# First attention of a four-layer kernel: Q and K projected for two heads at once and laid out by DMAs; one copy moved in the rotary projections

## The chip, the cores and the metric

The kernel runs on one core of a Trainium2 chip. The metric is the device time of one execution in microseconds (us). The kernel before takes 2742.26 us, the median of 3 runs from 2741.52 to 2743.34 us.

## What is computed

Four layers run one after the other on `x` (8 batches of 512 rows of 256), each added to `x` behind a layer norm: a causal cross attention with 16 heads of 64 whose inputs and weights are rounded to fp8, a quantized feed-forward, a cross attention with heads of 16, and a block of rotary self attention with a mixture of experts. The change touches the first attention and one copy in the rotary projections. Of the reference, the first attention is

```python
q = jnp.einsum('bpm,hmd->bphd', fp8_round(query_input), fp8_round(W_Q)) + b_Q
k = jnp.einsum('bpm,hmd->bphd', fp8_round(key_input), fp8_round(W_K)) + b_K
v = jnp.einsum('bpm,hmd->bphd', fp8_round(value_input), fp8_round(W_V)) + b_V
scores = jnp.einsum('bqhd,bkhd->bhqk', q, k) / attn_scale
scores = jnp.where(causal[None, None], scores, jnp.float32(IGNORE))
pattern = jax.nn.softmax(scores, axis=-1)
z = jnp.einsum('bkhd,bhqk->bqhd', v, pattern)
out = jnp.einsum('bqhd,hdm->bqm', z, W_O) + b_O
```

and of the self attention, where `_rotate_half(x)` is `[-x2, x1]` of the two halves of a head,

```python
q = q * cos + _rotate_half(q) * sin
k = k * cos + _rotate_half(k) * sin
```

## The kernel before

**First attention** (`phase_l0_attention`, from L188). 8 batches times 16 heads make 128 heads, n = 0 to 127. Scores need more precision than one fp32r product gives, so Q and K are split in a high part (the value rounded to fp32r) and a low part (what is left). One product then makes high Q with high K and low Q with high K at once: `Q1` holds a head's high Q in partitions 0 to 63 and its low Q in 64 to 127, and `K1` holds high K twice. A second product of `Q1` with `K2` (low K in partitions 0 to 63, zeros below) adds high Q with low K. To get a head's 64 rows in both halves of the partitions, the weights `wq` and `wk` hold each head's 64 columns twice (`double`, L606 to L610), so a projection of one head fills 128 partitions with two equal halves.

There is one loop over steps n from -3 to 131, and each engine has its own program of it, written out by hand; semaphores tie them. In step n, with LEAD = 3, the engines do the following, in this order:

- TensorE (PE): the K projection of head n+2 (L681, 2 matmuls of 512 columns), the scores of head n+1 (L700 and the mask L702, three sets: query block 3, block 2, blocks 0 and 1), the Q projection of head n+3 (L671, 2 matmuls), in even steps the product of V with the probabilities of the pair of heads that was finished (L729), in steps h = n mod 16 = 1, 3, 9, 11 a part of the output projection (L741), a V projection (L659) in eight of the 16 steps (seven of them 7, 8, 10, 12, 13, 14 and 15 for the next batch, one in step 0), the transposes of head n's probabilities (L716), and in steps 6 and 11 the transposes of the next context and x.
- VectorE (DVE): a copy of head n-1's transposed probabilities (L468), low K of head n+2 (L489), the row maxima of head n+1 (L459), low Q of head n+3 (L482), the reciprocals of the sums (L476) and one scaling (L497), the addition of an output part (L506), and one stage of the next batch's fp8 rounding and layer norm in each of steps 0 to 6 and 8 to 10.
- ScalarE (ACT): high K (L580), the large copy of transposed probabilities (L588), high Q (L573), the exponentials (L565), in even steps the copy of z (L596), and copies of V, context and x.
- GpSimd (POOL): scaling of three of the four probability blocks (L349).
- SyncE (SP): loads only. `x[i]` and the context of batch i are loaded in a loop in which each context load waits for `ctxb_ready`, so that the loads of later batches stand behind it.

Q and K share one PSUM bank (MISC). The K projection waits for low Q (`q_lo`), the next Q projection for high and low K (`k_hi`, `k_lo`). The score banks have one buffer: each set of head n+1 waits for the exponentials of the same set of head n. The product with V waits for both copies of transposed probabilities of both its heads (`taken_013` from ACT, `taken_2` from DVE).

Before the steps, DVE rounds the three weight tensors through `stages`, and ACT doubles `wq` and `wk` (L609).

**Rotary projections** (`phase_rotary_projections`, from L1744). Per batch PE transposes the normed x (L158), ACT copies it to `xT` (L1862), PE projects K (L1836), Q (L1844) and V (L1849); DVE turns K (L1912 to L1916) and Q (L1925 to L1929) and makes the low parts; ACT makes the high parts (L1869, L1877). ACT's program per batch is: copy to `xT`, high K, copy of V, high Q. DVE is one batch ahead with the norm: the normed x of batch i+1 is ready and transposed before high Q of batch i is made.

Of the kernel before, what the change touches and what calls it, by code (L numbers as in the profile page):

```python
# [16 lines left out]
P = 128  # L17
# [170 lines left out]
def phase_l0_attention(nc, X, consts, wts_ld, x, ctx, W_Q, W_K, W_V, W_O, b_Q, b_K, b_V, b_O):  # L188
# [7 lines left out]
    with ExitStack() as stack:  # L196
        def sb(name, shape, dt=F32):
# [11 lines left out]
        bq, bk, bv = sb("bq", [P, H]), sb("bk", [P, H]), sb("bv", [P, NPAIR])  # L209
# [10 lines left out]
        V = sb("V", [P, 2, TT, H * DH0])  # L220
        Q1, K1, K2 = (sb(n, [P, SLOTS, S], F32R) for n in ("Q1", "K1", "K2"))
# [6 lines left out]
        stages = sb("stage", [P, WN])[:, :], probs[:, :, :].rearrange("p s n -> p (s n)")[:, 0:WN]  # L228
# [4 lines left out]
        size_ready, wts_ready, doubled, tables_ready = (  # L233
            sem(n) for n in ("size_ready", "wts_ready", "doubled", "tables_ready"))
# [8 lines left out]
        k_psum, k_hi, k_lo = sem("k_psum"), sem("k_hi"), sem("k_lo")  # L243
        rows_psum, max_ready, exp_ready = sem("rows_psum"), sem("max_ready"), sem("exp_ready")
# [13 lines left out]
        def is_head(n):  # L258
            return 0 <= n < N

        def pair_of(n):

            return n // 2 - 1 if n % 2 == 0 and 2 <= n <= N else None

# [29 lines left out]
        def _(sp):  # L294
# [10 lines left out]
            for i in range(1, B):  # L305
                sp.dma_start(rows_of(X, i, 0, TT).rearrange("p (t d) -> p t d", t=TT),
                             x[i].rearrange("(t p) d -> p t d", p=P)).then_inc(x_ld[i], 16)

                sp.wait_ge(ctxb_ready, i)
                sp.dma_start(ctx_in[:, :].rearrange("p (t d) -> p t d", t=TT),  # L310
                             ctx[i].rearrange("(t p) d -> p t d", p=P)).then_inc(ctx_ld, 16)
            sp.wait_ge(ctx_ld, 16 * B)

        @block.gpsimd
        def _(pool):
            with nc.allow_non_contiguous_dma(reason="biases of 1024 values, once"):
                for half in range(2):
                    for b_sb, b_in in ((bq, b_Q), (bk, b_K)):
                        pool.dma_start(b_sb[half * DH0:(half + 1) * DH0, :],
                                       b_in.rearrange("h d -> d h")).then_inc(wts_ld, 16)  # L320
                for e in range(2):
                    pool.dma_start(bv[e * DH0:(e + 1) * DH0, :], b_V.rearrange("(g e) d -> e d g", e=2)[e]
                                   ).then_inc(wts_ld, 16)
# [41 lines left out]
        def _(dve):  # L365
# [65 lines left out]
            for n, w in enumerate((wv, wq, wk)):  # L431
                dve.wait_ge(stage_ld[n % 2], 32 * (n // 2 + 1))
                src = [a for a in (stages[n % 2], t8[:, :], h8[:, :], mag, big[:, :], m16[:, :])]
                if n:
                    src = [a.rearrange("p (c h d) -> p (c h) d", c=DC, h=H) for a in src]
                    dst = w[:, :, :, 0, :].rearrange("p c h d -> p (c h) d")
                else:
                    dst = w[:, :, :].rearrange("p c n -> p (c n)")
# [39 lines left out]
            def q_part(m):  # L478

                dve.wait_ge(q_hi, m + 1)  # L480
                lo = Q1[DH0:P, m % SLOTS, :]
                dve.scalar_tensor_tensor(out=lo, in0=ps[DH0:P, MISC:MISC + S], scalar=bq[DH0:P, m % H:m % H + 1],  # L482
                                         in1=lo.bitcast(F32), op0=ALU.add, op1=ALU.subtract).then_inc(q_lo, 1)

            def k_part(m):
                dve.wait_ge(k_hi, m + 1)
                if m >= SLOTS:
                    dve.wait_ge(rows_psum, ALL_SETS * (m - SLOTS + 1))
                dve.scalar_tensor_tensor(out=K2[0:DH0, m % SLOTS, :], in0=ps[0:DH0, MISC:MISC + S],  # L489
                                         scalar=bk[0:DH0, m % H:m % H + 1], in1=K1[0:DH0, m % SLOTS, :].bitcast(F32),  # L490
                                         op0=ALU.add, op1=ALU.subtract).then_inc(k_lo, 1)
# [17 lines left out]
            for n, i, h in steps(-LEAD):  # L509
                if is_head(n - 1):  # L510
                    take_turned(n - 1)
                if is_head(n + LEAD - 1) and n > -LEAD:
                    k_part(n + LEAD - 1)
                if is_head(n + 1):
                    row_max(n + 1)
                if is_head(n + LEAD):
                    q_part(n + LEAD)
                if is_head(n + 1):
# [3 lines left out]
                    invert_sums(n + 1, 2)  # L522
                for place in (FIRST, SECOND):
# [6 lines left out]
        def _(act):  # L530

            def copy_x(i):
                act.wait_ge(turned_x, i + 1)
                if i >= 2:
                    act.wait_ge(q_psum, H * (i - 1))
# [4 lines left out]
            def copy_ctx(i):  # L540
                act.wait_ge(turned_ctx, i + 1)
                if i >= 2:
                    act.wait_ge(k_psum, H * (i - 1))
# [25 lines left out]
            def q_part(m):  # L569
                act.wait_ge(q_psum, m + 1)  # L570
                if m >= SLOTS:
                    act.wait_ge(rows_psum, ALL_SETS * (m - SLOTS + 1))
                act.activation(Q1[:, m % SLOTS, :], ps[:, MISC:MISC + S], ACT.Identity, bias=bq[:, m % H:m % H + 1]  # L573
                               ).then_inc(q_hi, 1)

            def k_part(m):
                act.wait_ge(k_psum, m + 1)
                if m >= SLOTS:
                    act.wait_ge(k_lo, m - SLOTS + 1)
# [2168 lines left out]
```

## Time and profile before

| | |
|---|---|
| median of 3 runs | 2742.26 us |
| the profiled execution | 2746.45 us, span of its instructions 2744.8 us |
| busy over the span | PE 86%, weight loads 58%, DVE 71%, ACT 58%, POOL 34% |
| first attention | from the start to about 906 us; its steps run from 51.7 us |
| rotary projections | about 1580 to 1759 us |
| mean granted clock of TensorE | 0.941 |

Busy shares over the whole span mix stages with different limits, so the stages of the change are read by themselves. A few matmul records are missing in the trace (of 256 matmuls on L671, 225 are there), so PE's busy time is a little low, and a "wait" can start at a missing record. In the timeline, starts of instructions are more reliable than their ends: instructions of one engine overlap by their start-up and drain.

### The profile page before, as it was taken

Reading aid. Unit: us, or ns where it says so; the run is one execution under the profiler, and the core shown is the slowest. Engines: PE = TensorE matmul, PEld = TensorE weight load, DVE = VectorE, ACT = ScalarE, POOL = GpSimd, SP = SyncE. Lnnn points to the kernel's source line nnn. Section 1 sums busy time; section 2 is a strip of 40 time slices with the busy share of each in tenths; the row PEclk is TensorE's granted clock in tenths of the full one; section 3 lists DMA queues with packets and bytes.
Section 4 is the critical chain, followed back from the end, with each engine's and each line's share of the span. In section 5 each row is a group of like instructions: output and inputs, shape, how many; then the busy total and the mean of one; then the engine's idle time right before and its main releaser. Section 6 shows DMA issues by size and latency. Waiting matters only on the chain. (4 is left out here: it accounts for less than half of the span.)

```text
span 2744.8 us, 46182 instructions
## 1 busy us (share of the span) xinstructions
PE 2361.9 (86%) x15767; PEld 1587.3 (58%) x15845; DVE 1940.9 (71%) x3658; ACT 1581.5 (58%) x2855; POOL 925.2 (34%) x1003
## 2 busy tenths in 40 slices
PE   2899999999999587699999666699999579999998
PEld 1676676776677355333333233355555458888886
DVE  6877877877877488688888456577776356666664
ACT  3777777777777143377777411176666245454443
POOL 3544445454544111111111111113333334444453
PEclk8999999999999899699999878799999679999999
DMA  4000000000000477433333012322221335454542
GB/s 102 16 1 16 17 1 16 16 1 9 1 1 1 127 245 237 142 94 100 115 94 96 22 48 71 100 73 75 67 75 38 93 126 155 146 147 139 151 141 56
DMA packets 178455, 217.83 MB, mean 79 GB/s; under 512 B 45343, under 2 KB 123424, under 8 KB 178240
## 3 DMA queue, kind: packets, MB, share of 16 engines
q1 hardware_dynamic: 162560, 181.16, 21.6%
q0 software_dynamic: 15680, 33.88, 5.1%
q8 instruction: 125, 2.05, 0.3%
q14 instruction: 90, 0.74, 0.1%
HBM read 156.16 MB, written 64.55 MB: 80 GB/s over the span
## 5 line engine op out<-in xcount | busy, mean ns | idle before, releaser
L349 POOL TENSOR_SCALAR l_row_probs<-l_row_probs,l_sums_inv 128x384 f32<-128x384 f32 (+2 forms) x384 | 374.1, 990 | 462.6 <-DVE l_sums_inv L476 462.6
L1090 DVE TENSOR_REDUCE l_maxes<-l_ps 128x2 fp32r<-128x1024 f32 x256 | 311.3, 1222 | 64.7 <-PE l_ps L968 61.1
L1143 ACT ACTIVATE l_probs<-l_ps 128x1024 f32<-128x1024 f32 x256 | 258.1, 1022 | 91.8 <-PE l_ps L1007 91.4
L565 ACT ACTIVATE l_row_probs<-l_ps,l_minus_max 128x512 f32<-128x512 f32 (+3 forms) x512 | 262.2, 530 | 0.9 <-DVE l_minus_max L459 0.9
L1090 DVE TENSOR_REDUCE sa_maxes<-sa_ps 128x2 fp32r<-128x1024 f32 (+3 forms) x256 | 204.0, 820 | 80.8 <-PE sa_ps L976 80.8
L700 PE MATMUL l_ps<-l_K,l_Q 128*128 128x256 f32 (+2 forms) x1024 | 253.2, 367 | 0.1
L459 DVE TENSOR_REDUCE l_minus_max<-l_ps 128x1 f32<-128x512 f32 (+3 forms) x512 | 213.3, 473 | 0.2 <-PE l_ps L702 0.2
L1143 ACT ACTIVATE sa_probs<-sa_ps 128x1024 f32<-128x1024 f32 (+1 forms) x192 | 165.8, 878 | 82.7 <-PE sa_ps L1016 82.7
L700 PEld LDWEIGHTS l_ps<-l_K,l_Q 128*128 128x128 f32 x1024 | 164.4, 190 | 24.8 <-issue 0.3
L716 PE MATMUL l_ps<-ident,l_row_probs 128*128 128x128 f32 x1280 | 164.3, 275 | 1.7 <-POOL l_row_probs L349 1.4
L2552 ACT ACTIVATE X<-ex_ps 128x512 f32<-128x512 f32 x114 | 68.3, 599 | 165.3 <-PE ex_ps L2494 165.3
L716 PEld LDWEIGHTS l_ps<-ident,l_row_probs 128*128 128x128 f32 x1280 | 142.4, 140 | 22.5 <-issue 11.1
L2620 DVE TENSOR_TENSOR X<-X,ex_ps 128x512 f32<-128x512 f32 x114 | 78.3, 687 | 106.5 <-ACT X L2552 106.5
L489 DVE SCALAR_TENSOR_TENSOR l_K<-l_ps,l_bk,l_K 64x512 fp32r<-64x512 f32 x128 | 95.0, 742 | 82.7 <-ACT l_K L580 82.2
L729 PE MATMUL l_ps<-l_probs,l_V 128*64 128x512 f32 (+3 forms) x1024 | 151.9, 439 | 1.0 <-ACT l_probs L588 0.9
L2441 POOL DMA_INDIRECT out_dram<-X,rt_put x76 | 83.0, 1092 | 190.7 <-DVE X L2605 171.6
L1036 PE MATMUL l_ps<-l_probs,l_V 128*32 128x512 f32 x1024 | 136.6, 607 | 11.6 <-ACT l_probs L1143 10.5
L2494 PE MATMUL ex_ps<-ex_x_hi,ex_w_hi 128*128 128x512 f32 x456 | 144.6, 399 | 0.9 <-ACT ex_x_hi L2540 0.9
L2494 PE MATMUL ex_ps<-ex_x_lo,ex_w_hi 128*128 128x512 f32 x456 | 144.1, 398 | 0.0
L2494 PE MATMUL ex_ps<-ex_x_hi,ex_w_lo 128*128 128x512 f32 x456 | 144.0, 397 | 0.0
L573 ACT ACTIVATE l_Q<-l_ps,l_bq 128x512 fp32r<-128x512 f32 x128 | 88.1, 688 | 96.7 <-PE l_ps L671 96.7
L2508 PE MATMUL ex_ps<-ex_w_hi,ex_h_hi 128*128 128x256 f32 x456 | 130.5, 286 | 6.3 <-DVE X L2605 4.8
(367 smaller groups left out, 5795.7 us busy)
## 6 DMA issues: line engine op xcount, KB each, us to landing
ex_raw<-in_L_ffn_w_dram SPq DMA_DIRECT2D x171, 256.0 KB, 3.6
l_QS<-l_q SPq DMA_DIRECT2D x192, 64.0 KB, 2.2
l_KS<-l_k SPq DMA_DIRECT2D x192, 64.0 KB, 2.2
sa_QS<-sa_q SPq DMA_DIRECT2D x192, 64.0 KB, 2.2
l_v<-kv_V SPq DMA_DIRECT2D x8, 1024.0 KB, 6.8
l_V<-l_v SPq DMA_DIRECT2D x32, 256.0 KB, 2.6
sa_KS<-sa_k SPq DMA_DIRECT2D x192, 32.0 KB, 1.8
X<-in_x_dram SPq DMA_DIRECT2D x8, 512.0 KB, 5.2
```

The costliest lines, as they stand in the source:

```text
L349: pool.tensor_scalar(part, part, sums_inv[:, n % 2, qt:qt + 1], None, ALU.mult).then_inc(scaled, 1)
L459: ins = dve.tensor_reduce(minus_max[:, n % 2, qt:qt + 1], ps[:, at:at + (qt + 1) * P], AX, ALU.max, negate=True)
L489: dve.scalar_tensor_tensor(out=K2[0:DH0, m % SLOTS, :], in0=ps[0:DH0, MISC:MISC + S], scalar=bk[0:DH0, m % H:m % H + 1], in1=K1[0:DH0, m % ...
L565: act.activation(row_probs[:, n % 2, to:to + w], ps[:, at:at + w], ACT.Exp, bias=minus_max[:, n % 2, qt:qt + 1], accum_out=sums[:, n % 2, ...
L700: pe.matmul(ps[:, at:at + made], Q1[:, s, qt * P:(qt + 1) * P], keys[:, s, 0:made], start=first, stop=False)
L716: mm = pe.transpose(ps[:, to:to + P], row_probs[:, n % 2, at:at + P], ident[:, :])
L729: mm = pe.matmul(ps[e * DH0:(e + 1) * DH0, OUT + kb * P:OUT + S], V[:, i % 2, kb, m % H * DH0:(m % H + 1) * DH0], probs[:, m % SLOTS, COLS ...
L1036: mm = pe.matmul(ps[32 * j:32 * j + 32, self.OUT + q0:self.OUT + S], self.V[:, g % GROUPS, kb, j % self.kv_group, :], self.probs[:, (2 * g ...
L1090: dve.tensor_reduce(self.maxes[:, n % 3, slot:slot + HALF + 1:HALF], ps[:, to:to + 2 * BANK].rearrange("p (e m) -> p e m", e=2)[:, :, off: ...
L1143: act.activation(self.probs[:, n % 4, :, to:to + w], ps[:, at:at + 2 * BANK].rearrange("p (e m) -> p e m", e=2)[:, :, 0:w], ACT.Exp, scale ...
L2494: mm = pe.matmul(dst, w[:, slot, at + c * 256 + u * P:at + c * 256 + (u + 1) * P], x[:, j % 2, c * ROWS:(c + 1) * ROWS], start=(k == 0), s ...
L2508: mm = pe.matmul(ps[:, OUT + t * D:OUT + (t + 1) * D], hh[:, m % 2, t * P:(t + 1) * P], w[:, slot, at:at + D], start=(n == 0 and k == 0 an ...
```

## The change

Q and K are projected for two heads (a pair) at once, with weights that are no longer doubled: partitions 0 to 63 hold the even head, 64 to 127 the odd one. This happens in every second step (n odd, pair (n+3)/2). ACT makes `Q_hi` and `K_hi` of the pair, DVE `Q_lo` of the pair and, with one instruction for each head, low K into `K2`. SP lays the parts out with 8 DMAs per pair within SBUF, each 64 partitions of 2 KB: high Q and low Q of each head into the halves of `Q1`, high K twice into `K1`. The second score product takes `Q_hi` of the pair instead of `Q1`. The order of a step changes: PE projects Q ahead of the scores and K behind them; ACT makes high Q first, then copies transposed probabilities, then makes high K; DVE makes low Q ahead of the row maxima and low K behind the reciprocals. SP issues all loads of x at the start. In the rotary projections ACT copies x of batch i+1 to `xT` ahead of high Q of batch i.

The diff, cut to its core:

```diff
-        wq = sb("wq", [P, DC, H, 2, DH0], BF16)
-        wk = sb("wk", [P, DC, H, 2, DH0], BF16)
-        wv = sb("wv", [P, DC, H * DH0], BF16)
+        wq, wk, wv = (sb(n, [P, DC, H * DH0], BF16) for n in ("wq", "wk", "wv"))
...
+        Q_hi, Q_lo, K_hi = (sb(n, [P, 2, S], F32R) for n in ("Q_hi", "Q_lo", "K_hi"))
...
+        def projected_in(n):
+            return (n + LEAD) // 2 if (n + LEAD) % 2 == 0 and n + LEAD < N else None
...
+            def spread(to, rows, pair, src, signal):
+                for m in (2 * pair, 2 * pair + 1):
+                    sp.dma_start(to[rows, m % SLOTS, :].bitcast(F32), src[half_of(m), pair % 2, :].bitcast(F32)
+                                 ).then_inc(signal[pair % 2], 16)
+            load_ctx(1)
+            for n, i, h in steps(-LEAD):
+                pair = projected_in(n)
+                if pair is not None:
+                    sp.wait_ge(q_hi, pair + 1)
+                    if pair >= 2:
+                        sp.wait_ge(rows_psum, ALL_SETS * (2 * pair - 2))
+                    spread(Q1, slice(0, DH0), pair, Q_hi, q_put)
+                    sp.wait_ge(q_lo, pair + 1)
+                    spread(Q1, slice(DH0, P), pair, Q_lo, q_put)
+                    sp.wait_ge(k_hi, pair + 1)
+                    spread(K1, slice(0, DH0), pair, K_hi, k_put)
+                    spread(K1, slice(DH0, P), pair, K_hi, k_put)
+                if n >= 0 and h == 8 and i + 2 < B:
+                    load_ctx(i + 2)
...
 (DVE)
+            def k_part(pair):
+                dve.wait_ge(k_hi, pair + 1)
+                if pair >= 2:
+                    dve.wait_ge(rows_psum, ALL_SETS * (2 * pair - 2))
+                for m in (2 * pair, 2 * pair + 1):
+                    half = half_of(m)
+                    dve.scalar_tensor_tensor(out=K2[half, m % SLOTS, :], in0=ps[half, MISC:MISC + S],
...
             for n, i, h in steps(-LEAD):
                 if is_head(n - 1):
                     take_turned(n - 1)
-                if is_head(n + LEAD - 1) and n > -LEAD:
-                    k_part(n + LEAD - 1)
+                if projected_in(n) is not None:
+                    q_part(projected_in(n))
                 if is_head(n + 1):
                     row_max(n + 1)
-                if is_head(n + LEAD):
-                    q_part(n + LEAD)
                 if is_head(n + 1):
                     invert_sums(n + 1, 0)
                     scale_last(n + 1)
                     invert_sums(n + 1, 1)
                     invert_sums(n + 1, 2)
+                if projected_in(n) is not None:
+                    k_part(projected_in(n))
...
 (ACT)
-            def double(n):
...
             for n, i, h in steps(-LEAD):
-                if is_head(n + LEAD - 1) and n > -LEAD:
-                    k_part(n + LEAD - 1)
+                if projected_in(n) is not None:
+                    q_part(projected_in(n))
                 if is_head(n - 1):
                     take_turned(n - 1)
-                if is_head(n + LEAD):
-                    q_part(n + LEAD)
+                if projected_in(n) is not None:
+                    k_part(projected_in(n))
...
 (PE)
             def score_rows(n):
-                pe.wait_ge(q_lo, n + 1)
+                pair = n // 2
+                pe.wait_ge(q_put[pair % 2], 64 * (pair // 2 + 1))
+                pe.wait_ge(k_put[pair % 2], 64 * (pair // 2 + 1))
                 pe.wait_ge(k_lo, n + 1)
...
-                        for keys, first in ((K1, True), (K2, False)):
-                            pe.matmul(ps[:, at:at + made], Q1[:, s, qt * P:(qt + 1) * P], keys[:, s, 0:made],
-                                      start=first, stop=False)
+                        pe.matmul(ps[:, at:at + made], Q1[:, s, qt * P:(qt + 1) * P], K1[:, s, 0:made],
+                                  start=True, stop=False)
+                        pe.matmul(ps[:, at:at + made], Q_hi[:, pair % 2, qt * P:(qt + 1) * P], K2[:, s, 0:made],
+                                  start=False, stop=False)
...
-            pe.wait_ge(doubled, 2)
+            pe.wait_ge(wts_ready, 2)
...
             for n, i, h in steps(-LEAD):
-                if is_head(n + LEAD - 1) and n > -LEAD:
-                    project_k(n + LEAD - 1)
+                if projected_in(n) is not None:
+                    project_q(projected_in(n))
                 if is_head(n + 1):
                     score_rows(n + 1)
-                if is_head(n + LEAD):
-                    project_q(n + LEAD)
+                if projected_in(n) is not None:
+                    project_k(projected_in(n))
...
 (rotary projections, ACT)
+                if has_next:
+                    copy_x(i + 1)
                 act.wait_ge(q_ready, nth(i, q_ready, 1))
                 act.activation(q_hi[:, :], q_cos[:, :], ACT.Copy).then_inc(hi_ready, 1)
+            copy_x(0)
+            pipeline(act, B, body)
```

## Rows read from the trace of the kernel before

**Rows 1.** 100 us: busy PE, PEld, DVE, ACT, POOL (count); clock, DMA share, GB/s.

```profile
300.00:400.00 100.00, 92.84 (x604) 69.28 (x613) 79.34 (x192) 75.74 (x185) 49.49 (x53) 1.00 0.04 12
```

**Rows 2.** Waits of PE from 60 to 890 us: us in total, times, longest.

```profile
PE l_ps L671 <- DVE l_K L489: 37.4, 48, 1.8
PE l_ps L681 <- DVE l_Q L482: 14.4, 34, 1.6
```

**Rows 3.** Grouped by line, 60 to 890 us: a DVE instruction on 128 partitions.

```profile
L506 DVE TENSOR_TENSOR X<-X,l_ps 128x512 f32<-128x512 f32 x30 | 20.6, 688 | 15.9 <-PE l_ps L741 15.9
```

**Rows 4.** Timeline of steps 7, 8 and 9 of a batch: start, us, engine, line.

```profile
217.11 0.59 PE L671 MATMUL l_ps<-l_xnT,l_wq 128*128 128x512 bf16 x2 [0.45 <-DVE l_K L489]
...
217.74 0.69 ACT L573 ACTIVATE l_Q<-l_ps,l_bq 128x512 fp32r<-128x512 f32 x1 [0.64 <-PE l_ps L671]
...
218.33 0.68 ACT L565 ACTIVATE l_row_probs<-l_ps,l_minus_max 128x512 f32<-128x512 f32 x1
...
218.59 0.76 DVE L482 SCALAR_TENSOR_TENSOR l_Q<-l_ps,l_bq,l_Q 64x512 fp32r<-64x512 f32 x1
...
219.40 0.60 PE L681 MATMUL l_ps<-l_ctxT,l_wk 128*128 128x512 bf16 x2 [0.18 <-DVE l_Q L482]
...
220.69 0.42 DVE L468 COPY l_probs<-l_ps 128x256 f32<-128x256 f32 x1
...
221.57 0.74 DVE L489 SCALAR_TENSOR_TENSOR l_K<-l_ps,l_bk,l_K 64x512 fp32r<-64x512 f32 x1 [0.45 <-ACT l_K L580]
...
222.46 0.59 PE L671 MATMUL l_ps<-l_xnT,l_wq 128*128 128x512 bf16 x2 [0.76 <-DVE l_K L489]
...
222.98 2.38 PE L729 MATMUL l_ps<-l_probs,l_V 128*64 128x512 f32 x16
...
225.28 1.31 PE L716 MATMUL l_ps<-ident,l_row_probs 128*128 128x128 f32 x10
...
229.19 0.59 PE L671 MATMUL l_ps<-l_xnT,l_wq 128*128 128x512 bf16 x2
229.62 3.62 PE L741 MATMUL l_ps<-l_wo,l_zT 128*128 128x256 f32 x16
```

**Rows 5.** Timeline at the end of a step 5: the longest stage of the next context.

```profile
207.38 1.31 DVE L392 COPY_PREDICATED l_ctxb<-l_m,l_big 128x1024 bf16<-128x1024 uint16 x1
```

**Rows 6.** Timeline of the start: the second doubling of weights and the first Q projection.

```profile
49.76 1.91 ACT L609 ACTIVATE l_wk<-l_wk 128x2048 bf16<-128x2048 bf16 x1 [4.68 <-DVEq L447]
...
51.72 1.03 PE L671 MATMUL l_ps<-l_xnT,l_wq 128*128 128x512 bf16 x2 [12.85 <-ACT l_wk L609]
```

**Rows 7.** DMAs: SP's time for six issues; issues with KB each and us to landing.

```profile
1114.85 3.90 SPq L924 DMA_DIRECT2D l_QS<-l_q  x6
...
l_QS<-l_q SPq DMA_DIRECT2D x192, 64.0 KB, 2.2
...
l_V<-l_v SPq DMA_DIRECT2D x32, 256.0 KB, 2.6
...
l_q<-kv_q_lo SPq DMA_DIRECT2D x8, 512.0 KB, 8.2
```

**Rows 8.** A wait of DVE in the rotary projections, all 8 batches.

```profile
DVE rp_k_cos L1912 <- PE rp_ps L1836: 34.4, 8, 8.0
```

**Rows 9.** Timeline of the rotary projections, from one batch to the next.

```profile
1647.95 1.09 PE L158 MATMUL rp_ps<-ident,rp_xn 128*128 128x128 f32 x8 [0.68 <-DVE rp_xn L1232]
...
1651.48 1.06 ACT L1877 ACTIVATE rp_q_hi<-rp_q_cos 128x1024 fp32r<-128x1024 f32 x1 [3.73 <-DVE rp_q_cos L1929]
1652.44 1.25 ACT L1862 ACTIVATE rp_xT<-rp_ps,rp_gain 128x512 f32<-128x512 f32 x2
...
1653.74 2.82 PE L1836 MATMUL rp_ps<-rp_xT,rp_wk 128*64 128x512 f32 x3 [4.71 <-ACT rp_xT L1862]
```

**Rows 10.** Busy time and granted clock of two stretches of the rotary projections.

```profile
1632.97:1637.00 4.03, 4.02 (x5) 1.21 (x6) 1.75 (x9) 0.00 (x0) 1.26 (x2) 0.53 0.93 322
...
1649.00:1653.70 4.70, 0.03 (x1) 0.00 (x0) 3.43 (x3) 2.21 (x3) 0.00 (x0) 0.65 0.00 0
```

More of the change, by code:

```diff
@@ L243, in phase_l0_attention @@
         k_psum, k_hi, k_lo = sem("k_psum"), sem("k_hi"), sem("k_lo")
+        q_put, k_put = ([sem(f"{n}_put_{r}") for r in range(2)] for n in ("q", "k"))
         rows_psum, max_ready, exp_ready = sem("rows_psum"), sem("max_ready"), sem("exp_ready")
@@ L311, in _ @@
                              ctx[i].rearrange("(t p) d -> p t d", p=P)).then_inc(ctx_ld, 16)
+            def spread(to, rows, pair, src, signal):
[17 more added lines that the diff above has]
+                    load_ctx(i + 2)
+            for r in range(2):
+                sp.wait_ge(q_put[r], 64 * (N // 4))
+                sp.wait_ge(k_put[r], 64 * (N // 4))
             sp.wait_ge(ctx_ld, 16 * B)
@@ L316, in _ @@
             with nc.allow_non_contiguous_dma(reason="biases of 1024 values, once"):
[L317 to L323, printed above, removed]
+                for b_sb, b_in in ((bq, b_Q), (bk, b_K), (bv, b_V)):
+                    for e in range(2):
+                        pool.dma_start(b_sb[e * DH0:(e + 1) * DH0, :], b_in.rearrange("(g e) d -> e d g", e=2)[e]
+                                       ).then_inc(wts_ld, 16)
             pool.dma_start(bo[:, :], b_O.partition_broadcast(P)).then_inc(wts_ld, 16)
@@ L567, in exponent, with q_part, k_part @@
                                        accum_out=sums[:, n % 2, qt:qt + 1]).then_inc(exp_ready, 1)
[L569 to L579, printed above, removed]
-                act.activation(K1[:, m % SLOTS, :], ps[:, MISC:MISC + S], ACT.Identity, bias=bk[:, m % H:m % H + 1]
-                               ).then_inc(k_hi, 1)
+            def q_part(pair):
+                act.wait_ge(q_psum, pair + 1)
+                if pair >= 2:
+                    act.wait_ge(rows_psum, ALL_SETS * (2 * pair - 2))
+                    act.wait_ge(q_put[pair % 2], 64 * (pair // 2))
+                act.activation(Q_hi[:, pair % 2, :], ps[:, MISC:MISC + S], ACT.Identity,
+                               bias=bq[:, pair % NPAIR:pair % NPAIR + 1]).then_inc(q_hi, 1)
+            def k_part(pair):
+                act.wait_ge(k_psum, pair + 1)
+                if pair >= 2:
+                    act.wait_ge(k_lo, 2 * (pair - 1))
+                    act.wait_ge(k_put[pair % 2], 64 * (pair // 2))
+                act.activation(K_hi[:, pair % 2, :], ps[:, MISC:MISC + S], ACT.Identity,
+                               bias=bk[:, pair % NPAIR:pair % NPAIR + 1]).then_inc(k_hi, 1)
             def take_turned(n):
@@ L618, in _ @@
             size(2)
-            double(1)
-            double(2)
             act.wait_ge(wts_ld, 16 * 8)
@@ L1858, in _, with copy_x @@
             sem.start(act, v_ready)
-            with act.Fori(0, B) as i:
+            def copy_x(i):
                 act.wait_ge(x_turned, nth(i, x_turned, 1))
```

82 lines of the change are left out of this document (40 added, 42 removed).

## Prediction

> **What bounds the kernel now.** I read the busy times of a stretch of the first attention first [rows 1]. TensorE is busy for 92.8 of 100 us at a granted clock of 1.00 (its level of 2.4 GHz), while DVE has 79, ACT 76 and POOL 49. So the stage is bound by TensorE's own instructions, with small waits. The list of waits says which [rows 2]: between 60 and 890 us PE stood for 37.4 us in front of a Q projection for low K, and 14.4 us in front of a K projection for low Q, 51.8 us together. Both exist because Q and K share one PSUM bank that ACT and DVE must empty. The timeline shows them in one step, 0.18 us ahead of K and 0.76 us ahead of Q [rows 4]. In the rotary projections the picture is another: PE transposes x at 1647.95, and its next matmul comes at 1653.74, because ACT makes high Q at 1651.48 before it copies x at 1652.44 [rows 9]. There the cycle of the four engines is the bound, not one of them.
>
> Something over 0.2% (5.5 us) is about what a measurement of this kernel can tell from no change.
>
> **Matmuls removed.** Per head there are now 2 matmuls for Q and 2 for K; afterwards a pair has 2 and 2. One projection holds PE for 0.43 us: Q at 229.19, the next instruction at 229.62 [rows 4]. 64 pairs lose two projections each: 64 x 2 x 0.43 = 55 us. All of it is on PE's path. The scores keep their number and width of matmuls; that the stationary operand of the second is another tile I cost at nothing, since each matmul loads its weights anyway.
>
> **Waits, old and new.** This decides the result, so I lay the new order of a pair of steps end to end, with 0 at the start of the odd step, for the three pairs of a batch (7 and 8, 13 and 14, 15 and 0) in which PE's odd step is short. Durations are from [rows 4]. PE: Q 0 to 0.43. K and scores together last now from 219.40 to 222.46 less the wait of 0.76, that is 2.30, so the scores alone last 1.87 and end at 2.3. High Q starts 0.63 after its matmuls start (217.11 to 217.74), low Q 0.85 behind it (218.59), and ends 0.76 later, at 2.24. K can go at 2.3: no wait worth naming. High K starts at 2.9 and the exponentials 0.59 behind it (217.74 to 218.33), at 3.5. DVE has its reciprocals done 2.36 behind their start (218.33 to 220.69), at 5.9, and the exponentials end some 0.2 before that. Now DVE makes low K twice, 2 x 0.7, until 7.3, and only then copies the last block of transposed probabilities (0.42) until 7.7. PE meanwhile: K 2.3 to 2.7, a V projection to 3.2, transposes (1.31 busy, some 1.15 until the next) to 4.3, then the even step. Its last set of scores waits for the exponentials, which end at 5.7, so the scores end at 6.4 instead of 6.2. The product with V (L729) needs DVE's copy and starts at 7.75. New waits: 0.25 and 1.1, with those from late copies on ACT at 0.1 about 1.5 per pair. That is where the stall goes: not to low Q or K, but to the copy that stands behind low K on DVE.
>
> Steps 5 and 6: the odd step has no V projection, and behind low K stands a stage of the next context of 1.31 us [rows 5], so the product with V waits some 2.4 us, with the scores' share 3.1. Steps 1 and 2, 3 and 4, 9 and 10, 11 and 12: the output part takes PE 3.45 us more than a short step (3.62 busy, pipelined [rows 4]), DVE's low K lies beside it, and what is left is 0.1 to 0.6 per pair, 1.5 for the four. A batch then waits 3 x 1.5 + 3.1 + 1.5 = 9.1 us. The 830 us of [rows 2] are 8 batches less the first two steps, which have no product with V, say 7.9 of 105 us each, so 72 us against 51.8 now: 20 us given back. Bounds: no waits at all (72 less) and, from the rows, the waits as they are (20 less); upwards, a wait of a second low K or so in each pair, 64 x 0.76 = 49 us more. I take 72, since each term follows from the order in the queues.
>
> **ACT and DVE.** ACT loses 128 instructions of 0.69, DVE 64 of 0.76 [rows 4]. None is on the path by itself: both are under 80% [rows 1]. Low Q on 128 partitions I cost as on 64: an instruction of 128 x 512 takes 0.69 [rows 3], of 64 x 512 takes 0.76. If it cost double, 0.76 would be added to the wait for K in 64 pairs, at most 49 us.
>
> **The new waits and what is behind them.** PE's scores wait for the DMAs (`q_put`, `k_put`), with all of PE behind them. High K is ready 3.6 into an odd step. The four issues on SP take 4 x 0.65 = 2.6 [rows 7], and landing, between the 2.2 of 64 KB and the 2.6 of 256 KB [rows 7], gives 8.8. The scores that need it start a pair later, at 7.75 + 2.30 + 1.15 + 0.43 + 0.43 = 12.0. Slack 3 us: cost 0. ACT's high Q and high K wait for DMAs of two pairs earlier, 20 us old: 0. SP has 8 issues per pair, 5.2 us of some 12. It holds the context load of step 8 too, which waits for a signal long given. The six loads of x that are moved to the start (3 MB) stand behind the weights, ahead of the first spread and of one context load that DVE reads no earlier than step 0, over 10 us after the first Q: hidden.
>
> Here a rule of the skill speaks against the change. The Trainium skill (DMA: Bandwidth & Descriptors, Rules for kernel authors) says of two transfers to disjoint partition halves "Don't bother — they serialize", and gives about 2 us fixed per DMA. By its figures the eight would be served one after the other, which as an estimate adds 8 x 0.3 us of movement and stays within the slack. The sum by it is the same; only the rival below gets its weight from it. No run here shows such DMAs yet.
>
> **Start.** Without the second doubling of weights (1.91, the last thing ahead of the first Q [rows 6]) the steps begin 1.7 us earlier. Two projections ahead of the first scores instead of three, against one landing: 0 to 1. I take 2 in all.
>
> **Rotary.** The copy to `xT` can start when the transposes end, at 1649.1, not 1652.4: PE's next K projection 3.25 us earlier [rows 9], in 7 of 8 batches, 22.8 us. K is then ready earlier still if the clock holds. Now PE is idle from 1649.0 to 1653.7 and the clock granted in that stretch is 0.65; in the K projection after such a gap it is 0.53, the level of 1.2 GHz [rows 10]. With 1.4 us idle instead I expect 2.4 GHz, as the first attention keeps 1.00 with waits up to 1.8 [rows 1, 2]. The projection would then last little more than half as long. But DVE then binds: its whole wait for K is 34.4 in 8 batches, 8.0 in the first [rows 8], so 26.4 is the end of the gain. High Q 1.25 later than x's copy costs nothing: x's copy ends at 1650.4, ahead of Q's sum at 1651.4. I take 25, bounds 22.8 and 26.4.
>
> Beside it stands the Trainium skill (TensorE: Matmul & The Clock Gate, Part 1): idleness throttles the clock to 1.2 GHz and activity releases it. By that rule the sum is 26, by a clock that stays low 22.8. The trace agrees with the first half of it [rows 10].
>
> **Sum.** 55 - 20 + 2 + 25 = 62 us. The profiled execution has 2746.45 us with a span of 2744.8; the median of the runs is 2742.26, 0.15% below, and the same 62 us apply: 2680.
>
> **Rivals.**
> 1. The forecast, 2680; its own range 2664 to 2698. Chance 0.66.
> 2. The waits don't grow, or vanish: even steps have no projection, and ACT and DVE catch up. For it: both engines have spare time and lose work. Against it: the order of DVE's queue above. Waits as now give 2742 - 55 - 2 - 25 = 2660; none at all 2608. Chance 0.17.
> 3. The DVE queue costs more (low K dearer, POOL's scaling late): 49 us more waits, so that the first attention gains nothing: 2742 + 12 - 25 = 2729, or 2715 with half of them. Chance 0.10.
> 4. Slower: the spreads land late. The place is PE's wait for `k_put` ahead of each even head's scores. It decides from a landing of about 5.7 us (2.6 and the slack of 3.1). If each took the 8.2 of the 512 KB row [rows 7], 2.5 us x 64 = 160 us more: 2840. For it: eight DMAs in a row from one queue; against it: the median of the smaller rows, and 12 GB/s of traffic in this stage [rows 1]. Chance 0.06. A last 0.01 is that the two halves cancel.
>
> **Range and chances.** 2655 holds rival 2 in its mild form, 2706 part of rival 3; outside remain most of rival 4, the strong form of 2 and the end of 3. Faster 0.93 (1, 2 and 3), same 0.01, slower 0.06.
>
> **What would show it.** Right: PE's rows L671 and L681 with about 128 matmuls each; waits on low K and low Q nearly gone; a new wait of L729's line for DVE's copy of `probs` (L468's line), some 1 us in three pairs of a batch and over 2 in steps 5 and 6; a batch of about 101 us; landing under 3 us. In the rotary projections, the copy to `xT` right behind the transposes, a period 3.3 to 3.7 us shorter, K at clock 1.00. Wrong: a wait of the scores for a DMA, DVE's low Q at 1.5 us, or waits of L729 that are absent.

## The result and the profile after

The kernel after takes **2704.06 us**, the median of 4 runs from 2696.47 to 2708.06; the kernel before, run beside it, 2742.8 (2741.52 to 2743.39). The ratio is 0.9856, its 95% interval 0.9833 to 0.9879: 39 us less where 62 were forecast, on the side that was given 0.93 and inside the stated range, but 2 us from its end (2706) and 6 us beyond the 2698 at which the forecast's own range ends; the rest of the range was there for a rival. The profiled execution is the fastest of the four, 2696.47 us with a span of 2694.7, so its trace shows less of the loss than the median does.

First where the time went. In the profiled executions the first attention and what it hands over to end 20.5 us earlier (forecast 37), the rotary projections give 26.0 more (forecast 25), and 3 us lie behind them, where nothing was changed. The attention's share, by windows of 100 us (columns as in [rows 1]):

```profile
200.00:300.00 100.00, 90.58 (x591) 71.36 (x596) 74.64 (x191) 68.92 (x176) 47.97 (x54) 1.00 0.41 90
300.00:400.00 100.00, 90.52 (x581) 71.26 (x588) 73.00 (x185) 68.18 (x172) 49.48 (x54) 0.98 0.41 89
```

TensorE is idle for 9.5 us in 100, where it was for 7.2 [rows 1]. The traffic rose from 12 to 90 GB/s. And in the second row stands something new: a granted clock of 0.98. Before, every such window of the stage had 1.00. The waits of PE, 60 to 875 us:

```profile
PE l_ps L763 <- DVE l_probs L495: 56.0, 38, 2.7
PE l_ps L732 <- ACT l_row_probs L598: 6.5, 12, 1.5
PE l_ps L158 <- DVE X L539: 4.4, 7, 0.6
PE l_ps L712 <- DVE l_Q_lo L510: 4.1, 8, 1.6
PE l_ps L763 <- issue: 2.3, 7, 0.3
PE l_ps L750 <- POOL l_row_probs L380: 1.1, 1, 1.1
PE l_ps L763 <- ACT l_probs L623: 0.9, 1, 0.9
```

The waits of [rows 2] are gone, and in their place the product with V (L763, L729 before) waits for DVE's copy of the probabilities (L495, L468 before), as forecast. These rows add up to 75 us (forecast 72). PE waits for no DMA. Which part of DVE's queue makes it late, the timeline of DVE in a step 5 shows (start, us):

```profile
205.91 0.76 DVE L521 SCALAR_TENSOR_TENSOR l_K<-l_ps,l_bk,l_K_hi 64x512 fp32r<-64x512 f32 x1
206.70 1.23 DVE L423 COPY_PREDICATED l_ctxb<-l_m,l_big 128x1024 bf16<-128x1024 uint16 x1
207.96 0.42 DVE L495 COPY l_probs<-l_ps 128x256 f32<-128x256 f32 x1
```

That is low K of the odd head, the longest stage of the next context, and only then the copy, for which PE has been waiting since 206.0. DVE's own waits, 60 to 875 us, show that it is not short of time: it stands at the reciprocals, ahead of low K, for the exponentials.

```profile
DVE l_sums_inv L503 <- ACT l_row_probs L598: 109.8, 198, 1.6
```

The same product in PE's timeline: behind steps 5 and 6 at 208 and 310, behind a pair with a short odd step at 220, and in the first steps at 91:

```profile
91.46 3.95 PE L763 MATMUL l_ps<-l_probs,l_V 128*64 128x512 f32 x16 [2.00 <-DVE l_probs L495]
...
208.53 2.37 PE L763 MATMUL l_ps<-l_probs,l_V 128*64 128x512 f32 x16 [2.55 <-DVE l_probs L495]
...
220.69 1.73 PE L763 MATMUL l_ps<-l_probs,l_V 128*64 128x512 f32 x8 [1.28 <-DVE l_probs L495]
...
310.17 3.83 PE L763 MATMUL l_ps<-l_probs,l_V 128*64 128x512 f32 x16 [2.54 <-DVE l_probs L495]
```

Read the ones at 208.53 and 310.17 against each other: the same work behind the same wait, 2.37 us in the one and 3.83 in the other. The clock of the two stretches (columns as in [rows 1]) says why:

```profile
208.50:210.90 2.40, 2.37 (x17) 1.33 (x18) 2.11 (x7) 1.82 (x7) 0.16 (x1) 1.00 0.00 0
310.00:314.00 4.00, 3.83 (x17) 1.66 (x18) 3.35 (x13) 2.14 (x8) 1.63 (x2) 0.61 0.00 0
```

In one the 2.4 GHz level held; in the other part of the stretch ran at 1.2 GHz, which costs 1.5 us. A batch, taken from the first transpose of one context to the next (110.35, 211.99, 315.07, 416.71, 519.84, 621.46, 724.78 in PE's timeline), lasts 101.6 us where the clock held and 103.1 to 103.3 where it fell, against 105.1 before. It fell in three of the six batches that can be measured so, and twice ahead of them: behind the wait of 2.00 us at 91.46, and in step 6 of batch 0 (105.53), behind 2.54 us, where the product took 3.75 us.

The new DMAs, on the page's list of issues (KB each, us to landing):

```profile
l_K<-l_K_hi SPq DMA_DIRECT2D x256, 128.0 KB, 2.4
l_Q<-l_Q_hi SPq DMA_DIRECT2D x128, 128.0 KB, 2.3
l_Q<-l_Q_lo SPq DMA_DIRECT2D x128, 128.0 KB, 2.4
```

The rotary projections, in the timeline and the waits of the stage. The copy to `xT` (L1896) now follows its transposes, and PE waits 1.35 us in front of K (L1870) where it waited 4.71 [rows 9]:

```profile
1602.38 1.26 ACT L1896 ACTIVATE rp_xT<-rp_ps,rp_gain 128x512 f32<-128x512 f32 x2 [1.32 <-PE rp_ps L158]
...
1603.69 3.45 PE L1870 MATMUL rp_ps<-rp_xT,rp_wk 128*64 128x512 f32 x4 [1.35 <-ACT rp_xT L1896]
...
1604.79 1.06 ACT L1914 ACTIVATE rp_q_hi<-rp_q_cos 128x1024 fp32r<-128x1024 f32 x1 [1.15 <-DVE rp_q_cos L1969]
```

The wait of DVE that set the end of the gain fell from 34.4 [rows 8] to this:

```profile
DVE rp_k_cos L1952 <- PE rp_ps L1870: 8.7, 2, 6.9
```

From one batch to the next DVE now goes on without waiting for K (the columns of a timeline; the aggregate ends as `k_cos` begins, but so does K's projection, within 0.1 us, so these rows alone don't say which of the two sets the pace; a trace further down does):

```profile
1591.45 0.38 DVE L1239 BATCH_NORM_AGGREGATE rp_a_mean_var<-rp_a_stats 128x2 f32<-128x6 f32 x4
1591.81 0.68 DVE L1952 TENSOR_TENSOR rp_k_cos<-rp_ps,rp_cos 64x512 f32<-64x512 f32 x1
```

### The profile page after: what moved, and what is told of

The parts are those of the page before. It is cut to its first block and busy times, and to the rows that moved or that the text cites. A ratio compares the mean times of both kernels' runs of the same rounds, so it can differ in the third digit from the quotient of the medians.

```text
span 2694.7 us, 45993 instructions
## 1 busy us (share of the span) xinstructions
PE 2317.5 (86%) x15527; PEld 1580.9 (59%) x15589; DVE 1880.3 (70%) x3594; ACT 1504.3 (56%) x2725; POOL 917.7 (34%) x1003
## 5 line engine op out<-in xcount | busy, mean ns | idle before, releaser
L380 POOL TENSOR_SCALAR l_row_probs<-l_row_probs,l_sums_inv 128x384 f32<-128x384 f32 (+2 forms) x384 | 362.9, 960 | 450.3 <-DVE l_sums_inv L503 450.3
L1177 ACT ACTIVATE l_probs<-l_ps 128x1024 f32<-128x1024 f32 x256 | 258.0, 1022 | 90.7 <-PE l_ps L1041 90.3
L732 PE MATMUL l_ps<-l_K,l_Q 128*128 128x256 f32 (+2 forms) x512 | 206.2, 403 | 9.7 <-ACT l_row_probs L598 6.5
L763 PE MATMUL l_ps<-l_probs,l_V 128*64 128x512 f32 (+3 forms) x1024 | 159.2, 453 | 59.3 <-DVE l_probs L495 56.0
L734 PE MATMUL l_ps<-l_K,l_Q_hi 128*128 128x256 f32 (+2 forms) x512 | 167.3, 327 | 0.0
L763 PEld LDWEIGHTS l_ps<-l_probs,l_V 128*64 128x64 f32 x1024 | 81.8, 141 | 130.1 <-issue 107.9
L623 ACT ACTIVATE l_probs<-l_ps 128x1024 f32<-128x1024 f32 x128 | 132.0, 1031 | 38.9 <-PE l_ps L750 38.9
L1070 PE MATMUL l_ps<-l_probs,l_V 128*32 128x512 f32 x1024 | 135.8, 603 | 11.7 <-ACT l_probs L1177 10.6
L503 DVE RECIPROCAL l_sums_inv<-l_sums 128x1 f32<-128x1 f32 (+1 forms) x384 | 62.0, 162 | 110.5 <-ACT l_row_probs L598 109.8
```

The source lines that it names most:

```text
L380: pool.tensor_scalar(part, part, sums_inv[:, n % 2, qt:qt + 1], None, ALU.mult).then_inc(scaled, 1)
L732: pe.matmul(ps[:, at:at + made], Q1[:, s, qt * P:(qt + 1) * P], K1[:, s, 0:made], start=True, stop=False)
L734: pe.matmul(ps[:, at:at + made], Q_hi[:, pair % 2, qt * P:(qt + 1) * P], K2[:, s, 0:made], start=False, stop=False)
L763: mm = pe.matmul(ps[e * DH0:(e + 1) * DH0, OUT + kb * P:OUT + S], V[:, i % 2, kb, m % H * DH0:(m % H + 1) * DH0], probs[:, m % SLOTS, COLS ...
L1070: mm = pe.matmul(ps[32 * j:32 * j + 32, self.OUT + q0:self.OUT + S], self.V[:, g % GROUPS, kb, j % self.kv_group, :], self.probs[:, (2 * g ...
L1177: act.activation(self.probs[:, n % 4, :, to:to + w], ps[:, at:at + 2 * BANK].rearrange("p (e m) -> p e m", e=2)[:, :, 0:w], ACT.Exp, scale ...
```

## The experiments

**1 and 2. Each half of the change alone.** The first attention's part without the rotary copy moved, and the reverse:

```diff
 (rotary projections, ACT, in the kernel before)
-            with act.Fori(0, B) as i:
+            def copy_x(i):
...
+                if has_next:
+                    copy_x(i + 1)
                 act.wait_ge(q_ready, nth(i, q_ready, 1))
...
+            copy_x(0)
+            pipeline(act, B, body)
```

> The change with its rotary part undone: the attention's pairs alone. Two theories of the 38.7 us that the change gave in the median. Theory A (the trace of the changed kernel): the rotary part gives 26 us and the attention 20 us of the profiled execution; so this kernel is about 26 us slower than the changed kernel, near 2730, and its median is 12 to 21 us under the kernel before, its rotary projections as long as before. Theory B: the loss against the forecast lies in the rotary part or behind it; then this kernel is 35 us or more under the kernel before.

> The kernel before with the rotary copy moved alone. Theory A: 26 us faster, 2716 to 2717, the executions within 2 us of each other as those of the kernel before, since the spread of the changed kernel (12 us) comes from the attention. Theory B: the rotary part gives less than 20 us and brings the spread. The K projections behind the gap start at a granted clock of about 0.53 as in the changed kernel, and the period falls from 20.8 to 17.1 us.

Measured: the attention alone 2732.12 (2725.12 to 2734.29), ratio 0.9945 [0.9929, 0.9962]; the rotary copy alone 2723.43 (2720.55 to 2725.17), 0.9916 [0.9901, 0.9931]; both beside a kernel before of 2746.14. So 14.0 and 22.7 us, together 36.7 of the 38.7: the halves add up, and the larger edit brings less. The rotary half is worth its 22.7 by itself, less than the 26 expected, and its executions differ by 4.6 us where 2 were expected; the attention's is 23 us short of the 37 forecast. Most of what is to be explained lies there.

**3. Low K of the changed kernel ahead in DVE's queue.** The two instructions of low K go between the row maxima and the reciprocals, where DVE has to wait for ACT's exponentials anyway:

```diff
                 if is_head(n + 1):
                     row_max(n + 1)
+                if projected_in(n) is not None:
+                    k_part(projected_in(n))
...
-                if projected_in(n) is not None:
-                    k_part(projected_in(n))
```

> The changed kernel with DVE's two low K instructions between the row maxima and the reciprocals instead of behind the reciprocals. Theory A (the copy of turned probabilities stands behind low K on DVE, and the product with V waits for it): the copy comes about 1 us earlier in each pair, the 56 us of PE's wait of the product with V for DVE fall to 15 or less, batches take 97 to 99 us, 20 to 35 us faster than the changed kernel, the clock stays at 1.00 and the spread between executions gets small. Theory B (the product with V would wait as long for ACT's copy or for the exponentials in any case): the wait changes its releaser and the time stays within 5 us of the changed kernel.

Measured: 2652.7 (2649.57 to 2654.12), ratio to before 0.9658 [0.9645, 0.9671]; and, on another chip, 2649.84 (2649.03 to 2653.74), 0.965 [0.9634, 0.9666] (run as a base for experiment 8, below). That is 51 us faster than the changed kernel (93 against 39 us under the kernel before that was run beside each), more than the 20 to 35 expected of it. Waits of PE, 60 to 875 us, in the first of the two:

```profile
PE l_ps L763 <- ACT l_probs L623: 12.2, 22, 0.9
PE l_ps L763 <- DVE l_probs L495: 10.6, 9, 1.3
PE l_ps L732 <- ACT l_row_probs L598: 6.4, 12, 1.5
```

The wait of 56.0 us is 10.6, and 12.2 us have turned up as waits for ACT's copy. DVE's wait for the exponentials falls too, from 109.8 to 39.1 us (60 to 830 us, the end of the stage here): low K fills what was idle time.

```profile
DVE l_sums_inv L503 <- ACT l_row_probs L598: 39.1, 72, 0.6
```

In a window of 100 us, PE's idle time is half of that of the changed kernel and the clock is 1.00, as in all seven windows from 100 to 800 us:

```profile
300.00:400.00 100.00, 95.53 (x630) 74.92 (x628) 78.96 (x203) 73.99 (x189) 53.29 (x55) 1.00 0.44 96
```

The longest wait in front of a product with V of 16 matmuls is now 1.2 us, and the product behind it lasts its full-speed 2.37:

```profile
195.90 2.37 PE L763 MATMUL l_ps<-l_probs,l_V 128*64 128x512 f32 x16 [1.22 <-DVE l_probs L495]
```

A batch lasts 96.5 us, 5.1 less than one of the changed kernel whose clock held. Eight times that is 41 us of the 51; the rest are falls of the clock and the first steps. The place of low K in one queue is worth more than the whole change.

**4. Low K twice.** The other direction: each low K is made twice, first into a tile that nobody reads.

```diff
                 for m in (2 * pair, 2 * pair + 1):
                     half = half_of(m)
+                    dve.scalar_tensor_tensor(out=junk[half, pair % 2, :], in0=ps[half, MISC:MISC + S],
+                                             scalar=bk[half, pair % NPAIR:pair % NPAIR + 1],
+                                             in1=K_hi[half, pair % 2, :].bitcast(F32), op0=ALU.add, op1=ALU.subtract)
```

> The changed kernel with each low K instruction made twice, the first time into a tensor that nobody reads: 1.3 to 1.5 us more on DVE per pair, at the same place. Theory A: the wait of the product with V grows by that in the 32 pairs that wait now and partly in the others: 45 to 85 us slower than the changed kernel. Theory B: DVE has spare time (busy 73%), so under 10 us slower.

Measured: 2830.23 (2823.86 to 2832.5), ratio 1.03 [1.0285, 1.0316]: 126 us more than the changed kernel's 2704, well above both expectations. The work added on DVE is 128 x 0.76 = 97 us, so even all of it in front of PE would not make 126. PE's wait (60 to 1010 us, the whole stage) and the clock tell the rest:

```profile
PE l_ps L767 <- DVE l_probs L496: 125.9, 55, 4.0
```

```profile
100.00:200.00 100.00, 83.61 (x496) 61.54 (x493) 68.04 (x169) 58.98 (x148) 41.10 (x45) 0.89 0.34 74
200.00:300.00 100.00, 83.35 (x505) 62.82 (x504) 72.51 (x176) 56.76 (x147) 40.20 (x45) 0.91 0.35 75
```

The recorded wait grows by 70 us, inside the 45 to 85 that Theory A expected, and the clock is at 0.89 to 0.95 in every window of 100 us between 100 and 800. The expectation left out the clock: the waits cost twice, as themselves and in what runs slow behind them. That the copy stands behind low K on DVE is shown by both directions.

**5. Low K ahead in step 5 alone.** Same move, for one of the eight pairs of a batch, the one whose wait is 2.5 us:

```diff
+                if projected_in(n) is not None and h == 5:
+                    k_part(projected_in(n))
...
-                if projected_in(n) is not None:
+                if projected_in(n) is not None and h != 5:
                     k_part(projected_in(n))
```

> The changed kernel with DVE's low K between row maxima and reciprocals in step 5 of a batch alone; everywhere else it stays behind the reciprocals. Only the longest wait of the product with V (2.5 us in steps 5 and 6) shrinks, to about 1.3. Theory A (the granted clock falls behind those waits and its falls make the spread between executions): the clock is 1.00 between 100 and 800 us, every batch takes about the same time, near 100.5 us, executions lie within 4 us, 15 to 20 us under the changed kernel's median. Theory B (the clock falls for another reason, the DMAs or the shorter waits): only 8 x 1.2 = 10 us faster, falls of the clock and the spread stay.

Measured: 2684.93 (2682.19 to 2685.2), ratio 0.9777 [0.9764, 0.9791], against 2707.12 for the changed kernel on that chip (experiment 7): 22 us from one pair in eight, a little more than the 15 to 20 expected. The product of that pair, PE's timeline, and a window:

```profile
206.27 2.37 PE L765 MATMUL l_ps<-l_probs,l_V 128*64 128x512 f32 x16 [1.21 <-DVE l_probs L495]
```

```profile
300.00:400.00 100.00, 92.23 (x608) 72.55 (x607) 75.69 (x193) 69.63 (x179) 50.36 (x54) 1.00 0.41 90
```

The wait is 1.3 us shorter, 8 x 1.3 = 10.4 us in all, and every batch now lasts 100.35 us, none a slow 103. The other 12 us, by subtraction, are what the falls of the clock had cost. The two traces bear it out for the most part: the first attention ends 19.5 us earlier than in the changed kernel on that chip (its trace in experiment 7), 10.4 of them waits and 9.1 falls. Behind the waits of 1.2 us in these batches the clock stood; behind those of 2.5 it fell in some. The two long waits of the first steps, 2.65 and 2.01 us, which this edit does not touch, still have a fall behind them (products of 3.93 and 3.86 us).

**6. Low K in the next, even step**, behind the copy and ahead of the row maxima:

```diff
                 if is_head(n - 1):
                     take_turned(n - 1)
+                if n > -LEAD and projected_in(n - 1) is not None:
+                    k_part(projected_in(n - 1))
...
-                if projected_in(n) is not None:
-                    k_part(projected_in(n))
```

> The changed kernel with low K moved into the next even step, behind the copy of turned probabilities and ahead of the row maxima. The copy is then as early as it can be, but the row maxima of the even step come up to 1.4 us later. Theory A: the product with V no longer waits for DVE, yet the exponentials come later and the wait turns up at the next odd step (high Q behind the exponentials on ACT, so low Q, so the K projection): a batch of 97 to 101 us, between the changed kernel and the one with low K between maxima and reciprocals (2653). Theory B (only the copy's place matters): as fast as that one, within 5 us.

Measured: 2679.94 (2675.51 to 2683.53), ratio 0.976 [0.9747, 0.9773]; batches of 100.4 us, clock 1.00. The copy is no longer late, but the row maxima behind low K are, and with them the exponentials and ACT's copy of z; waits of PE, 60 to 875 us:

```profile
PE l_ps L763 <- issue: 13.6, 28, 0.5
PE l_ps L686 <- ACT l_zT L631: 12.4, 28, 0.6
PE l_ps L158 <- ACT l_zT L631: 8.9, 7, 1.3
PE l_ps L763 <- DVE l_probs L495: 7.1, 9, 0.9
```

Work taken from in front of one consumer was put in front of another. Half of the gain of experiment 3 is left, as Theory A had it.

**7. The spreads later.** Does the slack of the DMAs exist, and how large is it? SP's four DMAs of high K wait also until the scores of the pair before are done; the changed kernel itself was run beside it.

```diff
                     sp.wait_ge(k_hi, pair + 1)
+                    sp.wait_ge(rows_psum, ALL_SETS * 2 * pair)
                     spread(K1, slice(0, DH0), pair, K_hi, k_put)
```

> The changed kernel with SP's four DMAs of high K held back until the scores of the odd step's next head are done (about 2.8 us later in the pair). Theory A (3 us of slack, landing 2.4 us): no PE wait of the scores for a DMA, time within 5 us of the changed kernel. Theory B (the layout by DMAs is near the path and shares in the loss): a wait of the scores for K1 shows up and the kernel is 20 us slower or more.

> The changed kernel unchanged, for its spread. Theory A: executions differ by 8 to 12 us, this one's trace shows the same waits of the product with V (56 us) and another number of falls of the clock between 100 and 800 us than the first trace (there every second batch); each fall costs about 1.5 us. Theory B: the spread comes from DMAs or from later stages, and the first attention takes the same time in both traces.

Measured: 2711.09 (2705.94 to 2713.84) against 2707.12 (2702.34 to 2708.56): 4 us more, with overlapping ranges, so by the times alone not to be told from no change. PE's waits show the scores (L733 there) held, for the first time, by something other than the exponentials:

```profile
PE l_ps L764 <- DVE l_probs L496: 55.9, 38, 2.7
PE l_ps L733 <- issue: 8.3, 15, 1.2
```

The row names no releaser; since the held DMAs are the only thing that was changed, I read it as their lateness, which just reaches PE, in 15 places, by 1.2 us at most. So the slack is there, and the added delay was a little more than it.

The changed kernel run again shows the same wait of the product with V (55.9 us) and seven falls of the clock where its first trace had five; its first attention ends 5.5 us later. Its four executions differ by 6.2 us, less than the 8 to 12 expected.

**8. The projections' matmuls twice**, in the kernel of experiment 3, where little else holds PE:

```diff
-                for c in range(DC):
+                for c in [c for _ in range(2) for c in range(DC)]:
```

in both projections.

> The kernel with the low K placed between the row maximum and the reciprocal of the sums, once more, for a comparison on one chip with the kernel that has its projections twice: 2652.7 us before, expected 2649 to 2657.

> The same kernel with the matmuls of each Q and K projection of two heads issued twice: the first pass goes to the same PSUM group and is overwritten by the second, so the output is unchanged and TensorE alone has more to do. In the kernel without the 2.5 us waits TensorE sets the time of the first attention. Theory A (TensorE's matmuls of the projections lie wholly on the path, the term of 55 us in the prediction's sum): the time rises by those matmuls, 128 projections of two matmuls at 0.21 us, 54 us, less whatever of the remaining waits the longer stream absorbs, so +45 to +55 us on the kernel without the doubling. Theory B (the waits for VectorE and ScalarE set the end, and TensorE's work only fills them): under +20 us.

Measured: 2701.8 (2700.41 to 2704.16) against 2649.84 (2649.03 to 2653.74): 52 us for exactly as many matmuls as the change removed. PE is busy for 95.9 of 100 us, and its waits are those of experiment 3:

```profile
PE l_ps L763 <- ACT l_probs L623: 12.1, 22, 0.9
PE l_ps L763 <- DVE l_probs L495: 9.9, 9, 1.3
```

In this kernel the matmuls lie wholly on the path, and no wait swallows them.

## Where the prediction was right, and where its sum lost 24 us

**Matmuls removed** (55): 52 by experiment 8 in the medians, or 6.1 in place of 6.9 in a batch (102.6 against 96.5), 49 in eight. The 0.43 for a projection was a little high.

**Waits, old and new** (20 given back): the mechanism was right in place and, from batch 1 on, in size. The waits that go (51.8), the one that comes, its cause on DVE, 2.55 us in steps 5 and 6 (2.4 forecast) and 1.28 in the short pairs (1.1 forecast) are all in the rows. Before, all rows of PE's waits add up to 58.5, after to 75.5: 17 given back. One thing was wrong beside it, and counts as a step that failed. In batch 0 there is no output part of an earlier batch, so that all its early pairs are short: from the first projection to step 6 the changed kernel lost 4.0 us instead of gaining 1 or 2. The products of steps 2 and 4 waited 2.65 and 2.00 us there, where the four longer pairs of a batch had been given 1.5 together, and two falls of the clock (91.46 and 105.53) make 3 of the 4.0. The prediction took the batches as equal.

**The clock**, for which the sum had no term, is the step that failed and cost most. The prediction reckoned in the durations of a kernel whose longest wait was 1.8 us [rows 2], and its own forecast of a wait of 2.4 to 3.1 us went beyond what those rows covered. Behind such a wait the clock fell in some batches, 1.5 us each time, and in other executions in more (a batch of the changed kernel run again took up to 104.4 us). Experiment 5 puts it at about 12 us in the medians. The number of falls also differs between executions (five in one trace, seven in the other), which is one source of the spread of 12 us over the first 4 runs. It is not the only one: the kernel before spreads over 5 to 7 us where 7 or 9 of its executions were taken, and that of experiment 6 over 8 us although its clock is 1.00 from 100 to 800 us. Batch by batch, the kernels without the long wait are steady at 96.5 or 100.4 us. That one idle stretch lets the clock fall was stated here by rows of the rotary projections [rows 10] and by the Trainium skill (TensorE: Matmul & The Clock Gate, Part 1), and was used there alone; the rows at 310 agree with it.

**ACT and DVE**: low Q on 128 partitions takes 0.75 us, as taken. **Start**: the first Q starts at 49.22, 2.5 us earlier (2 forecast).

**DMAs**: cost 0, as forecast. They land in 2.3 to 2.4 us, between the two rows that bounded them; the slack was put at 3 us, and experiment 7 uses it up with 8.3 us of new waits.

The rule of the Trainium skill (DMA: Bandwidth & Descriptors, Rules for kernel authors) against transfers to partition halves changed nothing here: the halves had the time, and no run here shows whether they were served one after the other. The fixed 2 us or so per DMA that the Trainium skill gives (DMA: Bandwidth & Descriptors, Anatomy of one DMA — SWDGE (gpsimd) path) is for DMAs issued from GpSimd; the 2.3 to 2.4 us measured for these, issued from SP, lie near it.

**Rotary** (25, bounds 22.8 to 26.4): 26.0 in the profiled execution, 22.7 in the medians of the half alone. A period went from 20.5 to 21.0 us down to 17.1. But one step was wrong: K was expected at 2.4 GHz behind the shorter wait. In this trace it is not, in any batch. Columns as in [rows 10], the wait and the projection behind it:

```profile
1602.40:1603.69 1.29, 0.00 (x0) 0.00 (x0) 1.14 (x2) 1.24 (x2) 0.00 (x0) 0.88 0.00 0
1603.70:1607.00 3.30, 3.30 (x5) 0.99 (x6) 2.18 (x2) 1.06 (x1) 0.00 (x0) 0.53 0.00 1
```

K still runs at the level of 1.2 GHz, 0.53 as before, behind 1.29 us without a matmul and 8 short transposes ahead of them. The traces of experiments 2, 3 and 5 and of the changed kernel run again settle what that costs, since in each the K projection of batch 1 did run at 2.4 GHz. The rotary half alone:

```profile
1611.02 1.93 PE L1836 MATMUL rp_ps<-rp_xT,rp_wk 128*64 128x512 f32 x4 [1.36 <-ACT rp_xT L1862]
...
1616.18 0.65 DVE L1918 TENSOR_TENSOR rp_k_cos<-rp_ps,rp_cos 64x512 f32<-64x512 f32 x1
...
1634.33 0.68 DVE L1918 TENSOR_TENSOR rp_k_cos<-rp_ps,rp_cos 64x512 f32<-64x512 f32 x1 [1.06 <-PE rp_ps L1836]
```

Four matmuls take 1.93 us instead of 3.45, K is ready 1.5 us ahead of `k_cos`, and the period is 17.04 us (from 1599.14), as with the slow K. So the bound by DVE, which the prediction named as the end of the gain, holds with either clock. The quicker K even cost time: PE then stood for 2.12 us instead of 0.68 ahead of the next transposes, these and the next K ran at 1.2 GHz, and the next period was 18.15 us. With a later first `k_cos` (8.13 us of waiting instead of 6.89) that makes the stage 2.5 us longer than in the changed kernel's first trace, 23.6 us under the kernel before instead of 26.0, and near the median of 22.7.

**In sum**: of the 24 us between 2680 and 2704, 12 to 15 are falls of the clock (12 behind the waits that experiment 5 shortened, the rest in the first steps), 3 to 6 the matmuls, 2 to 3 the waits of the first steps of batch 0, and 2 to 3 the rotary part. These are estimates from single traces and medians, each known to 2 us or so; they add up to 19 to 27.

**The rivals**: no growth of the waits (2) did not happen, but experiment 3 shows that one move in DVE's queue would have made it so, at 2650 to 2653. A dearer DVE queue (3), 2715 to 2729, is the nearest: not because DVE costs more, but because PE pays for a wait twice. Late spreads (4) are excluded by landing and waits.

**Left open**: why the clock fell in some batches and held in others behind equal waits, and where the 3 us behind the rotary projections come from. They come with the first attention's part: from the last `k_cos` to the end the kernel before takes 1003.6 us, the attention alone 1000.8, the rotary half alone 1003.1.

## What to carry over

When an instruction moves in the queue of an engine that isn't the bound, ask who waits for what stands behind it, and place it where that engine waits anyway: here between the row maxima and the reciprocals, worth 51 us, as much as all the matmuls that the change removed. A new wait on TensorE in a stream that has kept its full clock is to be charged above its own length as soon as it is longer than any that the trace shows at that clock; look in each window for the granted clock before you call the rest explained. And lay out the first and the last batch of a pipeline by themselves.

## What the hardware showed beyond the expected

Behind waits of 2.5 us, in a stream busy for 90 of 100 us, TensorE's clock fell to a mean of 0.61 over the next 4 us in three of six batches (16 matmuls in 3.83 instead of 2.37 us), and once behind a wait of 2.00 us in the first steps; behind waits of 1.2 us, in the kernels of experiments 3 and 5, all windows from 100 to 800 us have 1.00. Shorter waits are not safe everywhere: at the end of the stage in experiment 6, two waits of 1.10 and 0.94 us with ten short transposes between them were followed by 0.59 (16 matmuls in 4.07 us), where the kernel of experiment 3 kept 1.00 behind a like wait of 0.94. In the rotary projections 1.3 us without a matmul behind a few transposes were enough for 0.53 in all batches of one trace, while behind an equal wait in batch 1 of four others four matmuls of K took 1.93 us, as at the full clock. Traffic of 90 GB/s within SBUF instead of 12 slowed none of the engines that the rows show: the product with V still takes 2.37 us, low K 0.76.
